# A post-norm attention and expert block: maxima from the rotated tile on two row groups, first norm summed in PSUM, wide rotation, slots written out

### What does this kernel compute?

```python
q = x @ Wq.T + bq;  k = x @ Wk.T + bk;  v = x @ Wv.T + bv     # 16 heads of 64
q, k = q * cos + rotate_half(q) * sin, k * cos + rotate_half(k) * sin
attn = softmax(q @ k.T / 8)                                   # per head, 256 x 256
x = layernorm(x + (attn @ v) @ Wo.T + bo)
gates = softmax(x @ gate_w);  top 2 of 8;  tok_w = sum of the two gates
y = sum over chosen experts of gelu(x @ w1 + b1) @ w2 + b2, times tok_w
out = layernorm(x + y)
```

### Which lines change?

The row maxima of all units are multiplied from `roped`: each head is two accumulating products with a contraction of 32 rows instead of one with 64. From unit 2 on, two neighbouring heads, which lie in two different groups of 32 partitions, are issued alternately into the two banks, and the pair waits for the reductions of all heads before it. The rotation is one multiplication by cosine, one by sine and two combinations per unit, each twice as wide, in place of eight instructions. The two biases (split into three bf16 parts) and the input are added by two further products per tile in `out_proj`; the first norm has four steps, read from PSUM, with no copy of the input in SBUF. The three filling slots become a straight sequence, and all slots are written out without a loop. The loads are cut anew, one of them issued from ScalarE's queue; constant fills, the repeat of a bias and the read of the biases change engines; projections alternate the two banks the other way round, and the values are made earlier in the slot.

```diff
 def run(eng, slot):
-            for T in range(-3, 1):
-                slot(T, 0)
-            with eng.Fori(0, 3) as it:
-                for T in range(1, 5):
-                    slot(T, it)
-            for T in range(13, 17):
+            for T in range(UNITS + 1):
                 slot(T, 0)
...
             def maxima(u, h, it):
-                if h == 0:
-                    need(pe, qk_in[u % 4], it * (16 * ROPE_DMAS) + 16 * ROPE_DMAS * (u // 4 + 1))
-                need(pe, max_done, n(it, UH, u, h - 1))
+                if u < 2:
+                    pe.wait_ge(rope_ready, 1 + h // 4 if u == 0 else 4)
+                    need(pe, max_done, n(0, UH, u, h - 1))
+                    rows = roped[32 * (h % 4):32 * (h % 4) + 32]
+                    for t in range(QT):
+                        for half in range(2):
+                            mm = nc.tensor.matmul(ps_s[h % 2][:, t * S:t * S + S],
+                                                  rows[:, u, half, 0, h // 4, t * P:t * P + P],
+                                                  rows[:, u, half, 1, h // 4, :],
+                                                  start=(half == 0), stop=(half == 1))
+                    mm.then_inc(s_ready, 1)
+                    return
+                if h % 2 == 1:
+                    return
+                pe.wait_ge(rope_ready, 2 * u + 2)
+                need(pe, max_done, UH * u + h)
+                even = roped[32 * (h % 4):32 * (h % 4) + 32, u % 2]
+                odd = roped[32 * (h % 4 + 1):32 * (h % 4 + 1) + 32, u % 2]
                 for t in range(QT):
-                    mm = nc.tensor.matmul(ps_s[h % 2][:, t * S:t * S + S],
-                                          qk[0:DH, u % 4, 0, h, t * P:t * P + P],
-                                          qk[0:DH, u % 4, 1, h, :], start=True, stop=True)
-                mm.then_inc(s_ready, 1)
+                    for half in range(2):
+                        mm0 = nc.tensor.matmul(ps_s[0][:, t * S:t * S + S], even[:, half, 0, h // 4, t * P:t * P + P],
+                                               even[:, half, 1, h // 4, :], start=(half == 0), stop=(half == 1))
+                        mm1 = nc.tensor.matmul(ps_s[1][:, t * S:t * S + S], odd[:, half, 0, h // 4, t * P:t * P + P],
+                                               odd[:, half, 1, h // 4, :], start=(half == 0), stop=(half == 1))
+                mm0.then_inc(s_ready, 1)
+                mm1.then_inc(s_ready, 1)
...
             def out_proj(b, it):
...
                 for t in range(QT):
+                    y = ps_m[0][:, t * HID:t * HID + HID]
+                    tok = b * S + t * P
+                    nc.tensor.matmul(y, row_share[:], bias_p[:], start=True, stop=False)
+                    nc.tensor.matmul(y, xT_sb[:, tok:tok + P], id_sb[:], start=False, stop=False)
                     for c in range(8):
-                        mm = nc.tensor.matmul(ps_m[0][:, t * HID:t * HID + HID], oT_sb[:, t, c, :],
-                                              wo_sb[:, c, :], start=(c == 0), stop=(c == 7))
+                        mm = nc.tensor.matmul(y, oT_sb[:, t, c, :], wo_sb[:, c, :], start=False, stop=(c == 7))
                 mm.then_inc(wo_done, 1)
...
+            for i in range(4):
+                project(0, i // 2, i % 2, 0)
+            pe.wait_ge(in_second, 16)
+            for h in range(UH):
+                if h == 4:
+                    pe.wait_ge(in_rest, 16)
+                project(1 + h // 4, h // 2 % 2, h % 2, 0)
+                maxima(0, h, 0)
+            turn_maxima(0, 0)
+            for c in range(4):
+                value(c // 2, c % 2, 0)
+            for h in range(EARLY):
+                maxima(1, h, 0)
+            run(pe, slot)
...
+            def rope(u, k):
+
+                both = slice(0, 2)
+                if k == 0:
+                    dve.wait_ge(rope_ready, 2 * u)
+                    products(u, both, by_cos, cos_sb, cos_ready)
+                if k == 1:
+                    products(u, both, by_sin, sin_sb, sin_ready)
+                if k == 2:
+                    dve.wait_ge(cos_ready, u + 2)
+                    dve.wait_ge(sin_ready, u + 2)
+                    if u >= 2:
+                        dve.wait_ge(qk_in[(u - 2) % 4], 16 * ROPE_DMAS * ((u - 2) // 4 + 1))
+                    rotate(u, both, 0).then_inc(rope_ready, 1)
+                if k == 3:
+                    rotate(u, both, 1).then_inc(rope_ready, 1)
...
+            def ln_one(b, k):
 
                 if k == 1:
-                    dve.wait_ge(wo_done, it * 2 + b + 1)
-                    nc.vector.tensor_tensor(attn[:], ps_m[0][:, 0:QT * HID].rearrange("p (t d) -> p t d", d=HID),
-                                            v_bias[:].unsqueeze(1).broadcast_to([P, QT, HID]),
-                                            ALU.add).then_inc(ln_step, 1)
+                    dve.wait_ge(wo_done, b + 1)
+                    for t in range(QT):
+                        last = nc.vector.bn_stats(st1[:, t, :], ps_m[0][:, t * HID:t * HID + HID])
                 if k == 2:
...
+                    dve.wait_ge(ln_step, LN_STEPS * b + 1)
                     for t in range(QT):
                         last = nc.vector.bn_aggr(mv1[:, t, :], st1[:, t, :])
...
+                if k == 3:
+                    dve.wait_ge(ln_step, LN_STEPS * b + 2)
+                    last = nc.vector.tensor_scalar(ve1[:], mv1[:, :, 1], EPS, None, ALU.add)
+                if k == 4:
+                    dve.wait_ge(rs1_ready, b + 1)
                     for t in range(QT):
...
+                        last = nc.vector.tensor_scalar(x1[:, QT * b + t, :], ps_m[0][:, t * HID:t * HID + HID],
+                                                       mv1[:, t, 0:1], rs1[:, t:t + 1], ALU.subtract, ALU.mult)
+                last.then_inc(ln_step, 1)
```

More of the change, by code:

```diff
@@ L89, in part_f @@
             return in_f[:, PACK_F[name][0]:PACK_F[name][1]]
-        wqk = [part_b(f"wqk{i}").rearrange("p (a c m) -> p a c m", a=2, m=P) for i in range(2)]
+        wqk = [[part_b("wqk00"), part_b("wqk01")],
+               [part_b("wqk1")[:, 0:4 * P], part_b("wqk1")[:, 4 * P:8 * P]]]
+        wqk = [[w.rearrange("p (a c m) -> p a c m", a=2, m=P) for w in of_unit] for of_unit in wqk]
         wv_sb = part_b("wv")
@@ L182, in postln_block @@
         in_first = sem("in_first")
+        in_table = sem("in_table")
         in_second = sem("in_second")
@@ L283, in _, with maxima_row, regroup @@
         def _(sp):
-            first, end = PACK_B["wqk0"][0], PACK_B["xT0"][1]
+            first, end = PACK_B["wqk00"][0], PACK_B["xT0"][1]
+            second = PACK_B["wqk01"][0]
             sp.dma_start(in_b[:, first:end], packed_b[:, first:end]).then_inc(in_first, 16)
-            sp.dma_start(in_b[:, 0:first], packed_b[:, 0:first]).then_inc(in_second, 16)
+            sp.dma_start(in_b[:, 0:second], packed_b[:, 0:second]).then_inc(in_second, 16)
             sp.dma_start(in_b[:, end:COLS_B], packed_b[:, end:COLS_B]).then_inc(in_rest, 16)
-            sp.dma_start(x_sb[:], x).then_inc(in_rest, 16)
+            def maxima_row(u):
+                sp.wait_ge(mT_ready, u + 1)
+                if u == 0:
+                    sp.wait_ge(pad_ready, 4)
+                    sp.wait_ge(pool_pad, 4)
+                sp.dma_start(qk[M_ROW:M_ROW + 1, u % 4, 0], mT_sb[:, u % 2, :]).then_inc(m_in[u % 2], 16)
+            def regroup(u):
+                sp.wait_ge(rope_ready, 2 * u + 2)
+                for g in range(4):
+                    for half in range(2):
+                        sp.dma_start(qk[32 * half:32 * half + 32, u % 4, :, g],
+                                     roped[32 * g:32 * g + 32, u % 2, half]).then_inc(qk_in[u % 4], 16)
             def slot(T, it):
@@ L292, in slot @@
                 if s["maxima"]:
[L293 to L299, removed]
-                if s["project"]:
[L301 to L312, removed]
+                    maxima_row(T + 1)
+                if s["project"]:
+                    regroup(T + 3)
+            regroup(0)
+            maxima_row(0)
+            regroup(1)
+            regroup(2)
+            sp.dma_start(in_f[:], packed_f).then_inc(in_late, 16)
+            sp.dma_start(exp_of[:], expert_of).then_inc(in_late, 16)
             run(sp, slot)
@@ L334, in project @@
             def project(u, g, a, it):
-                take(a, raw_ready, n(it, 4, u, 2 * g + a + 1))
-                tok = it * (2 * S) + (u // 2) * S
+                take(1 - a, raw_ready, n(it, 4, u, 2 * g + a + 1))
+                if u == 0 and g == 1:
+                    pe.wait_ge(in_table, 16)
+                tok = (u // 2) * S
                 for half in range(2):
-                    mm = nc.tensor.matmul(ps_m[a][:, half * S:half * S + S], wqk[u % 2][:, a, 2 * g + half, :],
-                                          xT_sb[:, bass.ds(tok, S)], start=True, stop=True)
```

(160 more changed lines are left out.)

158 lines of the change are left out of this document (45 added, 113 removed).

### What does the profiler show before the change?

The page is one execution under the profiler, slowest core; times in us unless marked ns, Lnnn a source line. Parts: engine busy times, 40 slices in busy tenths (PEclk is TensorE's granted clock), DMA queues, the critical chain, the costliest instruction groups (busy, mean ns, idle before and its releaser), DMA issues.

```text
span 290.5 us, 5961 instructions
## 1 busy us (share of the span) xinstructions
PE 235.2 (81%) x1765; PEld 135.4 (47%) x1785; DVE 235.3 (81%) x688; ACT 167.5 (58%) x327; POOL 20.6 (7%) x34
## 2 busy tenths in 40 slices
PE   1736899787799599799979996979599848899991
PEld 0111344454446345454555464546445635466671
DVE  5898786999988897989698979997995784656985
ACT  3911557596768657675757586859435636545210
POOL 5000000000000000000000000000280010000121
PEclk9999999999958955955586579778965777999997
DMA  7153113021211202030303030212110000000012
GB/s 274 61 140 72 34 40 70 7 66 29 56 38 38 56 19 64 9 72 0 73 1 72 1 72 6 67 24 49 46 30 0 3 1 0 2 0 2 37 39 72
DMA packets 20438, 12.66 MB, mean 44 GB/s; under 512 B 2732, under 2 KB 19396, under 8 KB 20420
## 3 DMA queue, kind: packets, MB, share of 16 engines
q1 hardware_dynamic: 20420, 12.44, 16.6%
HBM read 2.92 MB, written 1.05 MB: 14 GB/s over the span
## 4 chain that ended last, share of the span: by engine, by line
issue 71%; PE 18%; DVE 6%; ACT 2%; POOL 2%; POOLq 0%; DVEq 0%
PE ps_o L487 5%; PE ps_s L461 3%; PE ps_t L370 3%; PE ps_s L353 2%; POOL sd L742 1%; PE ps_t L471 1%; PE ps_o L385 1%; PE ps_o L485 1%; ACT hg L715 1%; PE ps_m L405 1%; PE ps_m L448 1%; DVE qk L778 1%; DVE qk L777 1%; ACT oT_sb L651 1%; POOL rs L764 1%
## 5 line engine op out<-in xcount | busy, mean ns | idle before, releaser
L812 DVE TENSOR_REDUCE row_max<-ps_s 128x2 bf16<-128x512 f32 x128 | 86.7, 679 | 19.8 <-PE ps_s L353 18.8
L656 ACT ACTIVATE probs<-ps_t 128x512 bf16<-128x512 f32 x128 | 74.5, 606 | 35.0 <-PE ps_t L370 34.4
L353 PE MATMUL ps_s<-qk 64*128 64x256 bf16 x256 | 65.4, 349 | 11.5 <-DMA qk<-roped 7.2
L370 PE MATMUL ps_t<-qk 128*128 128x256 bf16 x256 | 64.5, 346 | 3.5 <-DMA qk<-mT_sb 1.8
L638 ACT ACTIVATE raw<-ps_m,bqk 128x256 bf16<-128x256 f32 x128 | 51.0, 478 | 9.0 <-PE ps_m L338 5.0
L385 PE MATMUL ps_o<-v_sb,probs 128*128 128x65 bf16 x512 | 45.7, 221 | 3.9 <-DVE o_sb L834 3.4
L385 PEld LDWEIGHTS ps_o<-v_sb,probs 128*128 128x128 bf16 x512 | 40.0, 119 | 16.1 <-issue 6.2
L645 ACT CAST v_sb<-ps_m 128x512 bf16<-128x512 f32 x32 | 17.7, 590 | 45.8 <-remote 35.8
L338 PE MATMUL ps_m<-in_b 128*128 (+1 forms) x128 | 34.3, 386 | 8.0 <-DMA in_b<-in_packed_b 4.6
L370 PEld LDWEIGHTS ps_t<-qk 128*128 128x128 bf16 x256 | 16.5, 105 | 40.5 <-issue 25.8
L353 PEld LDWEIGHTS ps_s<-qk 64*128 64x128 bf16 x256 | 15.6, 102 | 26.3 <-DVE row_max L812 8.7
(11 more groups left out here) (105 smaller groups left out, 218.5 us busy)
## 6 DMA issues: line engine op xcount, KB each, us to landing
qk<-roped SPq DMA_DIRECT2D x128, 64.0 KB, 2.0
out<-y_sb SPq DMA_DIRECT2D x3, 256.0 KB, 2.1
in_b<-in_packed_b SPq DMA_DIRECT2D x1, 706.0 KB, 5.9
in_f<-in_packed_f SPq DMA_DIRECT2D x1, 586.0 KB
in_b<-in_packed_b SPq DMA_DIRECT2D x1, 516.0 KB, 3.8
in_b<-in_packed_b SPq DMA_DIRECT2D x1, 512.0 KB, 4.6
x_sb<-in_x SPq DMA_DIRECT2D x1, 512.0 KB, 6.7
qk<-mT_sb SPq DMA_DIRECT2D x16, 4.0 KB, 1.7
```

Of the source, the lines that this page charges most:

```text
L353: mm = nc.tensor.matmul(ps_s[h % 2][:, t * S:t * S + S], qk[0:DH, u % 4, 0, h, t * P:t * P + P], qk[0:DH, u % 4, 1, h, :], start=True, sto ...
L370: mm = nc.tensor.matmul(ps_t[h % 2][:, c * S:c * S + S], qk[:, u % 4, 1, h, c * P:c * P + P], qk[:, u % 4, 0, h, :], start=True, stop=True)
L656: nc.scalar.activation(probs[:, h % 4].rearrange("p c s -> p (c s)"), ps_t[h % 2][:], ACT.Exp, scale=DH ** -0.5).then_inc(exp_done, 1)
L812: nc.vector.tensor_reduce(row_max[:, u % 2, h, :], ps_s[h % 2][:].rearrange("p (t s) -> p t s", s=S), AX_X, ALU.max, negate=True).then_inc ...
```

### What were the times without the change?

| what | value |
|---|---|
| median of 3 runs | 292.61 us (292.4 to 294.48) |
| profiled execution, own time | 292.3 us |
| profiled execution, span | 290.5 us |
| mean granted TensorE clock | 0.824 of full speed |
| TensorE matmul busy | 235.2 us (81%) |
| TensorE weight load busy | 135.4 us (47%) |
| VectorE busy | 235.3 us (81%) |
| ScalarE busy | 167.5 us (58%) |
| GpSimd busy | 20.6 us (7%) |
| VectorE reductions for the maxima, 128 of 679 ns | 86.7 us |
| TensorE products for the maxima, 256 of 349 ns | 65.4 us |
| TensorE products for the exponentials, 256 of 346 ns | 64.5 us |

### What was expected?

Slots were taken as a mixture, TensorE setting the pace at the lower clock level, VectorE at the upper. 292.6 - 9 (slots) - 7 (start) - 1 (last norm) + 1 (pairs) gave about 276.6; predicted 276.5 us, range 259 to 289.

### What happened to the run time?

New time over old: 1.0314, so slower.

The changed kernel takes 301.73 us (median of 10 runs, 300.9 to 303.51) beside 292.66 us for the kernel before in the same series: 1.0314 of its time, 95% interval 1.0275 to 1.0353. It is slower by 3%, where about 276.5 us had been forecast.

What follows compares the result with a forecast made beforehand.

Steps and rivals of the forecast that it cites:

- the pairs lose the alternation of two banks: Maxima pairs: both banks must be read before the next pair starts; about 1 us taken off the gain.
- VectorE's work shrinks by about 1.2 us per unit: Rotation 0.55 and first norm at least 0.65 of 12 us; counted for little over half of 15 units, 8 to 10.
- TensorE pays nothing in streaming for the 32-row products: Maxima: twice as many columns streamed, at the same cost if the two row groups run side by side, as expected.
- row groups in turn: Maxima at lower clock: up to 3.4 us more per unit, about 315 us total; slower by over 1% had chance 0.09.
- the start saves 7 us: Start: regrouping DMA leaves the path, first load is smaller, constant fills leave VectorE's order; 7 us counted.
- The shorter last part: End of the kernel: the shorter last norm gives about 1 us.

### Why was the prediction wrong?

The main cause of the slowdown is the common wait of two heads: the next two products for the maxima may start only when both banks have been read. The changed kernel took 301.7 us, the kernel before 292.7 us. With the heads issued singly again from the 64-row tile, and everything else of the change kept, the kernel took 279.9 us, beside 294.3 us for the kernel before in that series; with the same 64-row products issued in pairs under the common wait it took 297.1 us. So the change without pairs gains 14 us, the common wait costs 17 us, and the step from 64-row to 32-row pairs about 6 us more. Put alone into the kernel before, the wait cost 10 us (304.0 beside 294.3 us).

The step that failed is the term "the pairs lose the alternation of two banks", which I saw and sized at about 1 us without a row behind it; it measured 17 us. The row was to be had from VectorE's order: between the two reductions of a pair stand a wide multiplication of 1.2 us, a wide combination of 0.67 us, or the last steps of the first norm with a wait of 0.73 us for GpSimd. With single heads a product waits for the reduction of the head two before it, and such work is hidden behind the other bank. With pairs it lies in TensorE's wait, which grew from 4.1 to 35.7 us over the execution, and TensorE, which takes its products in order, held back the exponentials too: ScalarE's wait for them grew from 34.4 to 82.1 us. Moving that work behind the second reduction, with no instruction added or removed, brought the changed kernel from 301.7 to 288.1 us.

The Trainium skill says in "TensorEngine Tiling (Array Packing)", section "Restrictions and Gotchas", that row tiling raises the pressure on PSUM and that different row tiles write to different banks. The trace agrees: the products of the two row groups, which start at most 0.04 us apart, took both banks of the maxima, and there was none left to work ahead in. But pairs of 64-row products without row groups took both banks too and brought the 17 us, so most of the price is the pairing's and not the row groups'.

- That VectorE's work shrinks by about 1.2 us per unit was right in kind and about twice too large. By the means of single instructions it comes out: the rotation saves 0.57 us per unit (1217 ns for twice 685 and for twice 667, 673 for twice 410 and for twice 413), and the first norm's steps take about 1.9 us per sequence after and 3.3 before, 0.7 us per unit. But neighbouring instructions of VectorE overlap by some 0.08 us, and with fewer of them that overlap goes too. From the second unit's maxima to the fifteenth's, 13 slots, VectorE's busy time fell from 150.8 to 143.6 us, 0.55 us a slot, and with single heads to 141.6 us, 0.71 a slot. With single heads these slots took 161.3 us, against 173.3 before: 12.0 us less, where 8 to 10 us had been forecast for a little over half of the units. The granted clock rose there from 0.77 to 0.90 too, so that VectorE's work brought the 12 us is not shown.
- That TensorE pays nothing in streaming for the 32-row products was right: the two groups' products start at most 0.04 us apart, and a pair takes as long from its first to its last start as a pair of 64 rows, 0.34 us at the upper clock level and 0.62 at the lower. So the way to the slower side that the prediction named, row groups in turn, is not what happened, though the time ended on that side. About 5.7 us still go with the 32-row pairs. The traces point to the moment when the banks are ready: 64-row products in turn finish the first head's bank one product early, two row groups finish both together, and VectorE waited 26.5 us for the products instead of 19.2. No run varied that alone.
- That the start saves 7 us was wrong. The first unit's maxima are sent at 23.3 us, not 31.0, but the second unit's at 43.5, not 43.0. The first product for the exponentials still starts 2.4 us earlier, at 30.4 us. By the trace of the changed kernel the first eight heads alternate with projections at 1.5 us a head, and VectorE waits 0.8 us for most of them; the second unit's rotation follows at 23.2 us. In the kernel before it ran from 16.8 to 21.1 us, begun while TensorE still waited for the first regrouped rows, and the first reduction followed it. No run tried another start.
- The shorter last part was right: 72.0 us in place of 74.2 from the fifteenth unit's maxima to the end, more than the 1 us counted.

With the pair undone, 279.9 us lies inside the forecast's range of 259 to 289 us and 3.4 us above the forecast 276.5 us, but partly by luck: the start gave nothing of its 7 us, the slots gave 12 us where 9 had been counted, and the last part 2.7 us where 1 had been.

### What carries over to other kernels?

Before two products are tied together, look at what the engine that empties their banks does between the two reads: it can enter the wait of the next pair, and an engine that works in order passes that wait on to everything behind it. Here most of it did: with that work moved away, the wait fell from 35.7 to 14.2 us. Two banks used in turn let producer and consumer drift apart by a step; two banks filled as one do not. If the pair is needed, let the consumer read both banks back to back and do its other work while the next pair is made; here that brought 301.7 us down to 288.1.

### What was not expected of the hardware?

The granted clock rose while the kernel slowed down: 0.824 before, 0.857 after, at 76% instead of 81% busy TensorE. A higher mean of the clock's two levels, 1.2 and 2.4 GHz, is therefore no sign of a faster kernel. With single heads it was 0.913 in a span of 275.9 us. Where the pair alone was put into the kernel before, the clock rose from 0.824 to 0.859 and TensorE's busy time fell from 235.2 to 219.3 us while its wait grew from 4.1 to 37.4; between single and paired 64-row heads in the changed kernel the clock fell, from 0.913 to 0.879, and the busy time stayed (226.2 and 225.7 us). This may be why the same wait cost 10 us there and 17 here; no run tests it.
